# Cross-attention: units of four heads of a row's 256 tokens in place of eight heads of 128, and a row transposed and projected as a whole

### What is the reference?

```python
def _L0_xattn_ref(Q, K, V, mask, Wq, Wk, Wv, Wo):
    q = (Q @ Wq.T).reshape(b, s, H, DK).transpose(0, 2, 1, 3)
    k = (K @ Wk.T).reshape(b, -1, H, DK).transpose(0, 2, 1, 3)
    v = (V @ Wv.T).reshape(b, -1, H, DK).transpose(0, 2, 1, 3)
    score = jnp.einsum('bhqd,bhkd->bhqk', q, k) / jnp.sqrt(jnp.float32(DK))
    score = jnp.where(mask == 0, jnp.float32(1e-09), score)
    attn = jax.nn.softmax(score, axis=-1)
    out = jnp.einsum('bhqk,bhkd->bhqd', attn, v)
    return out.transpose(0, 2, 1, 3).reshape(b, s, d) @ Wo.T
...
x = x + _L0_attn_ref(_layernorm(x), ...)
x = x + _L0_xattn_ref(_layernorm(x), ctx_1024, ctx_1024, mask, Wq, Wk, Wv, Wo)
x = x + _L0_ffn_ref(_layernorm(x), router_w, w1, w2, w3)
```

### What was edited?

A unit holds heads 4s to 4s+3 of all 256 tokens. Its product with the values takes four matmuls of 256 columns in place of eight of 128. Both 128-token halves of a row are now transposed and projected by one step each (`turn_att`, `project`, `copy_attT`, `residual`), and the order of the side steps on PE, ACT and DVE is new: `project(b-1)` ends the iteration of row b, `residual(b-1)` comes in the next iteration behind `maxima(b+1, 1)`, the transpose of the next queries' input waits for it, and the queries are made one place earlier. The router's logits come an iteration later, and the zeroed buffers share space with `y`.

```diff
         def scores(b, s):
-            n, f = s // DT, s % DT
             i, U = b % 2, UPR * b + s
             if s == 0:
                 for loaded in q_stacked:
@@ -1485,9 +1488,11 @@
                     pe.wait_ge(loaded, 32 * (b // R) + 32)
             if U > 1:
                 pe.wait_ge(exped, U - 1)
-            for h in range(HU):
-                mm = pe.matmul(m.scores[s % 2][:, h, 0:KX], qs[i][:, f * HU + h, n * P:(n + 1) * P],
-                               ks[b // R % 2][:, f * HU + h, b % R, :], start=(h % 4 == 0), stop=False, skip_group_check=True)
+            for n in range(NT):
+                for h in range(UH):
+                    mm = pe.matmul(m.scores[s % 2][:, n * UH + h, 0:KX], qs[i][:, s * UH + h, n * P:(n + 1) * P],
+                                   ks[b // R % 2][:, s * UH + h, b % R, :], start=(h == 0), stop=False,
+                                   skip_group_check=True)
             mm.then_inc(scored, 1)
...
         def values(b, s):
-            f, U = s % DT, UPR * b + s
+            U = UPR * b + s
             if s == 0:
                 pe.wait_ge(v_in[b % 3], 16 * (b // 3) + 16)
             pe.wait_ge(turn_read, U + 1)
-            if f == 0 and U > 0:
+            if s % 2 == 0 and U > 0:
                 pe.wait_ge(out_copied, U // 2)
-            for h in range(HU):
-                j = h % 4
-                mm = pe.matmul(m.out[32 * j:32 * j + 32, 2 * f + h // 4, :], vx[b % 3][:, f * HU + h, :],
-                               probsT[s % 2][0:KX, h, :], start=True, stop=True, tile_position=(0, 32 * j),
-                               skip_group_check=True)
+            p = probsT[s % 2][0:KX].rearrange("k (n h) t -> k h n t", n=NT)
+            for h in range(UH):
+                mm = pe.matmul(m.out[32 * h:32 * h + 32, NT * (s % 2):NT * (s % 2) + NT, :], vx[b % 3][:, s * UH + h, :],
+                               p[:, h], start=True, stop=True, tile_position=(0, 32 * h), skip_group_check=True)
             mm.then_inc(valued, 1)
...
         def turn_back(b, n):
-            pe.wait_ge(out_copied, NT * b + n + 1)
+            pe.wait_ge(out_copied, 2 * b + 2)
             for g in range(4):
-                mm = pe.transpose(m.misc[:, g * P:(g + 1) * P], outT[n][:, g, :], m.ident[:])
+                mm = pe.transpose(m.misc[:, g * P:(g + 1) * P], outT[g // 2][:, NT * (g % 2) + n, :], m.ident[:])
             mm.then_inc(back_made, 1)
 
-        def turn_att(b, n):
-            pe.wait_ge(back_read, NT * b + n + 1)
+        def turn_att(b):
+            pe.wait_ge(back_read, NT * b + NT)
             for k in range(DT):
-                mm = pe.transpose(m.misc[:, k * P:(k + 1) * P], att[:, k * P:(k + 1) * P], m.ident[:])
+                for n in range(NT):
+                    mm = pe.transpose(m.misc[:, k * S + n * P:k * S + (n + 1) * P], att[:, n, k * P:(k + 1) * P],
+                                      m.ident[:])
             mm.then_inc(att_made, 1)
 
-        def project(b, n):
-            pe.wait_ge(att_read, NT * b + n + 1)
-            for k in range(DT):
-                mm = pe.matmul(m.misc[:, 0:D], attT[:, k, :], wo[:, k, :], start=(k == 0), stop=(k == DT - 1))
+        def project(b):
+            pe.wait_ge(att_read, b + 1)
+            for n in range(NT):
+                for k in range(DT):
+                    mm = pe.matmul(m.misc[:, n * D:(n + 1) * D], attT[:, k, n * P:(n + 1) * P], wo[:, k, :],
+                                   start=(k == 0), stop=(k == DT - 1))
             mm.then_inc(proj_made, 1)
...
         for b in range(NB):
             more, ahead, old, done = b < NB - 1, b < NB - 2, b > 0, b > 1
 
+            if b > 2:
+                logits(b - 3)
             scores(b, 1)
-            if old:
-                if b > 1:
-                    pe.wait_ge(proj_read, NT * (b - 1))
-                else:
-                    pe.wait_ge(q_read, 3)
-                turn_back(b - 1, 0)
             subtract_max(b, 0)
             if old:
                 turn(b - 1, 3)
+                values(b - 1, 2)
             if ahead:
-                if old:
-                    pe.wait_ge(back_read, NT * (b - 1) + 1)
+                if done:
+                    pe.wait_ge(proj_read, b - 1)
+                elif old:
+                    pe.wait_ge(q_read, b + 2)
                 turn_n(b + 2)
             elif not more:
                 turn_records(0)
-            if old:
-                values(b - 1, 2)
 
             scores(b, 2)
-            if old:
-                if ahead:
-                    pe.wait_ge(nT_read, b + 1)
-                elif not more:
-                    pe.wait_ge(records_read, 1)
-                turn_att(b - 1, 0)
+            if ahead:
+                queries(b + 2)
             subtract_max(b, 1)
-            turn(b, 0)
-            if ahead:
-                if old:
-                    pe.wait_ge(att_read, NT * (b - 1) + 1)
-                queries(b + 2)
             if old:
                 values(b - 1, 3)
-            if done:
-                turn_row(b - 2)
+            turn(b, 0)
 
             scores(b, 3)
             if old:
                 if ahead:
                     pe.wait_ge(q_read, b + 3)
-                project(b - 1, 0)
+                elif more:
+                    pe.wait_ge(proj_read, b - 1)
+                else:
+                    pe.wait_ge(records_read, 1)
+                turn_back(b - 1, 0)
             subtract_max(b, 2)
             turn(b, 1)
             values(b, 0)
             if old:
-                pe.wait_ge(proj_read, NT * (b - 1) + 1)
+                pe.wait_ge(back_read, NT * (b - 1) + 1)
                 turn_back(b - 1, 1)
-
             if done:
-                logits(b - 2)
+                turn_row(b - 2)
+
             if 4 <= b < NB and b % 2 == 0:
                 count(b // 2 - 2)
             if more:
                 scores(b + 1, 0)
             if old:
-                turn_att(b - 1, 1)
+                turn_att(b - 1)
             subtract_max(b, 3)
             turn(b, 2)
             values(b, 1)
             if old:
-                project(b - 1, 1)
+                project(b - 1)
...
-        def copy_attT(b, n):
-            act.wait_ge(att_made, NT * b + n + 1)
-            act.copy(attT[:], m.misc[:, 0:D].rearrange("p (k t) -> p k t", k=DT)).then_inc(att_read, 1)
+        def copy_attT(b):
+            act.wait_ge(att_made, b + 1)
+            if b > 0:
+                act.wait_ge(proj_made, b)
...
                 evacuate(b - 1, 3)
             if ahead:
                 copy_nT(b + 2)
+
+            if ahead:
+                copy_q(b + 2)
+            exponentials(b, 1)
+            if old:
+                copy_out(b - 1, 3)
+            evacuate(b, 0)
+            if ahead:
+                first_q(b + 2)
             if done:
                 apply_row_norm(b - 2)
 
-            if old:
-                copy_attT(b - 1, 0)
-            exponentials(b, 1)
-            evacuate(b, 0)
-            if ahead:
-                copy_q(b + 2)
-            if old:
-                copy_out(b - 1, 3)
-            if ahead:
-                first_q(b + 2)
+            exponentials(b, 2)
+            evacuate(b, 1)
 
             if done:
                 copy_bT(b - 2)
-            exponentials(b, 2)
-            evacuate(b, 1)
-
             if old:
-                copy_attT(b - 1, 1)
+                copy_attT(b - 1)
             exponentials(b, 3)
             evacuate(b, 2)
...
         def maxima(b, s):
-            n, U = s // DT, UPR * b + s
+            U = UPR * b + s
             sc = m.scores[s % 2][:, :, 0:KX]
             if s == 0:
                 dve.wait_ge(zero_done, b + 1)
             dve.wait_ge(scored, U + 1)
-            if s == 0 and b > 2:
+            if s == 1 and b > 2:
                 copy_logits(b - 3)
             if s == 0 and b > 4 and b % 2 == 1:
                 copy_counts((b - 5) // 2)
-            dve.copy_predicated(sc, zero[b % 2][:, n, :].unsqueeze(1).broadcast_to((P, HU, KX)),
-                                masked_score[:].unsqueeze(2).broadcast_to((P, HU, KX))).then_inc(masked, 1)
+            dve.copy_predicated(sc.rearrange("p (n h) k -> p n h k", n=NT),
+                                zero[b % 2].unsqueeze(2).broadcast_to((P, NT, UH, KX)),
+                                masked_score[:].unsqueeze(2).unsqueeze(3).broadcast_to((P, NT, UH, KX))).then_inc(masked, 1)
...
             dve.wait_ge(back_made, t + 1)
             step(dve.reciprocal(rec[:], sums[:, :, HD:HD + 1]))
-            if t > 0:
-                dve.wait_ge(att_made, t)
-            dve.tensor_tensor(att[:].rearrange("p (h d) -> p h d", d=HD), sums[:, :, 0:HD],
+            if b > 0:
+                dve.wait_ge(att_made, b)
+            dve.tensor_tensor(att[:, n, :].rearrange("p (h d) -> p h d", d=HD), sums[:, :, 0:HD],
                               rec[:].broadcast_to((P, H, HD)), ALU.mult).then_inc(back_read, 1)
```

(135 more changed lines are left out.)

### What did one profiled run look like?

One profiled execution on the slowest core, in us unless ns is written; L12 is line 12 of the kernel. 1 busy time (PEld: TensorE's weight loads), 2 busy tenths in 40 slices (PEclk: granted clock), 3 DMA queues, 4 the chain that ended last, 5 costly groups with the idle time before them and its releaser, 6 DMA issues.

```text
span 1250.0 us, 29954 instructions
## 1 busy us (share of the span) xinstructions
PE 1130.5 (90%) x11749; PEld 979.0 (78%) x11749; DVE 593.0 (47%) x1187; ACT 518.2 (41%) x833; POOL 542.7 (43%) x651
## 2 busy tenths in 40 slices
PE   3699999999999998899988989998879899999995
PEld 2578787878778776677767767797778899999995
DVE  1355656555555554788866877521322222222221
ACT  1355555554545554577766766521112111111110
POOL 6534344434434222243554644544554354444442
PEclk9799999999999999899998989999989999999998
DMA  7563534525261612466656653687777788888882
GB/s 205 140 168 86 150 105 104 146 65 159 72 163 50 176 45 68 115 171 178 138 122 147 128 151 108 158 254 172 206 139 226 204 217 241 245 230 237 249 230 50
DMA packets 207737, 194.29 MB, mean 155 GB/s; under 512 B 62746, under 2 KB 164863, under 8 KB 207600
## 3 DMA queue, kind: packets, MB, share of 16 engines
q1 hardware_dynamic: 189408, 170.86, 48.7%
q0 software_dynamic: 15840, 18.77, 9.0%
q10 hardware_dynamic: 2352, 2.75, 0.7%
HBM read 152.25 MB, written 40.08 MB: 154 GB/s over the span
## 4 chain that ended last, share of the span: by engine, by line
PE 29%; DMA 21%; DVE 3%; issue 3%; SPq 1%; ACT 1%; POOL 1%; POOLq 0%; DVEq 0%; ACTq 0%
DMA out<-y,slot_row 12%; PE ps_scores L1640 10%; PE ps_out L1658 5%; DMA out<-y,out_row 4%; PE ps_turn L1509 3%; DMA q_stack<-q_scr 2%; PE ps_misc L1541 2%; PE ps_out L1521 2%; PE ps_scores L1496 2%; DMA q_scr<-qp 2%; PE ps_misc L1462 1%; PE ps_scores L1489 1%; DMA k_stack<-k_scr 1%; DVE y L2102 1%; PE ps_misc L1529 1%
## 5 line engine op out<-in xcount | busy, mean ns | idle before, releaser
L1640 PEld LDWEIGHTS ps_scores<-xgT,w 128*128 128x128 f32 x2272 | 266.2, 193 | 5.8 <-issue 1.3
L1640 PE MATMUL ps_scores<-xgT,w 128*128 128x128 f32 x2272 | 267.5, 276 | 1.2 <-DVE gate L2096 0.5
L792 ACT ACTIVATE sa_probs<-ps_scores 128x1024 f32<-128x1024 f32 x128 | 131.0, 1023 | 152.8 <-PE ps_scores L521 152.7
L1861 ACT ACTIVATE silu<-ps_scores 128x512 f32<-128x512 f32 x71 | 42.4, 597 | 363.0 <-PE ps_scores L1640 363.0
L1658 PE MATMUL ps_out<-w2s,gate 128*128 x560 | 138.8, 392 | 22.3 <-DVE y L2102 22.3
L2096 DVE TENSOR_TENSOR gate<-ps_scores,silu 128x512 f32<-128x512 f32 x71 | 49.0, 690 | 181.1 <-ACT silu L1861 180.9
L1658 PEld LDWEIGHTS ps_out<-w2s,gate 128*128 128x128 f32 x560 | 103.8, 195 | 37.1 <-issue 25.0
L1391 POOL DMA_INDIRECT out<-y,out_row x46 | 72.9, 1584 | 124.3 <-DMA out<-y,out_row 70.8
L946 DVE TENSOR_REDUCE sa_rowmax<-ps_scores 128x8 bf16<-128x1024 f32 x64 | 78.3, 1224 | 78.1 <-PE ps_scores L507 78.1
L946 DVE TENSOR_REDUCE sa_rowmax<-ps_turn 128x8 bf16<-128x1024 f32 x64 | 78.3, 1224 | 56.5 <-PE ps_turn L512 55.8
L2102 DVE TENSOR_SCALAR y<-ps_out,slot_share 128x256 f32<-128x256 f32 x70 | 33.8, 483 | 141.9 <-DMA out<-y,slot_row 102.1
(11 more groups left out here) (265 smaller groups left out, 2084.5 us busy)
## 6 DMA issues: line engine op xcount, KB each, us to landing
w<-in_w1T SPq DMA_DIRECT2D x71, 512.0 KB, 4.4
w<-in_w3T SPq DMA_DIRECT2D x71, 512.0 KB, 5.7
q_stack<-q_scr SPq DMA_DIRECT2D x96, 128.0 KB, 2.7
qs<-w_scr SPq DMA_DIRECT2D x24, 256.0 KB, 4.2
ks<-w_scr SPq DMA_DIRECT2D x24, 256.0 KB, 3.9
k_stack<-k_scr SPq DMA_DIRECT2D x48, 120.0 KB, 3.3
w_scr<-wp SPq DMA_DIRECT2D x7, 768.0 KB, 3.7
q_scr<-qp SPq DMA_DIRECT2D x14, 384.0 KB, 4.2
```

What stands on the lines that cost most here:

```text
L792: act.activation(probs[s % 2][:], m.scores[s % 2][:], ACT.Exp, scale=SCALE).then_inc(exped, 1)
L1640: mm = pe.matmul(h_ps[r % 2][:, j, c, :], w13[r % 3][:, j, k, c * P:(c + 1) * P], xgT[r % 2][:, k, :], start=(k == 0), stop=(k == DT - 1))
```

### How long did it take before?

| | |
|---|---|
| median of 3 runs | 1242.88 us (1239.24 to 1245.53) |
| the profiled execution | 1251.77 us, span 1250.0 us |
| busy: PE, PEld, DVE, ACT, POOL | 90%, 78%, 47%, 41%, 43% |
| mean granted TensorE clock | 0.972 |

### What was expected?

TensorE was taken to bound most rows. Waits of 2.8 us less 1.0 us of work give +1.8 us a row; eight rows pay about +14 us, first and last return 3: +11 us, 1254 us, range 1234 to 1272.

### Did it help?

New time over old: 1.0185, so slower.

The changed kernel takes 1265.3 us (median of 10, 1259.59 to 1271.32) against 1243.3 us of the kernel before in the same comparison (median of 10): ratio 1.0185, 95% interval 1.0155 to 1.0214. It is slower by 22 us, where 11 us were forecast, and above the median of 1254 us that was predicted, though inside the range.

The account below looks back on a forecast made before the run.

Parts of the forecast that it names:

- the waits that the new order adds: Cross-attention rows: TensorE waits 1.5 us for the residual, 1.0 for the first division, 0.3 for the copy; 2.8 a row.
- the product with the values gets cheaper: Each of 64 units: eight double-length matmuls take 0.3 to 0.45 us, not 0.64; saves 13 to 20 us in all.
- the first and last rows return 3 us: First and last rows of the cross-attention: they lack the added waits and return about 3 us.
- eight rows that pay in full: Eight of the 12 rows that make queries: each gains 1.8 us net, about +14 us together.
- rows that wait for DMA absorb the loss: Four or so of the 12 rows that make queries already wait for DMA and absorb the added 1.8 us.
- The way to the other side: Cross-attention: earlier queries shorten DMA waits, added VectorE waits hide in the rest, product's saving stands: 1230 us; faster: chance 0.20.

### Why the prediction had the direction right and the size too small

**The main cause of the slowdown.** The new order puts VectorE's residual behind the mask and maximum of the next unit, and its first division behind another mask and maximum, while TensorE waits for both. Rows of the cross-attention that took 17.0 and 17.2 us in turn now take 19.4 and 19.6 us, with TensorE busy for about 17 us in both kernels. In the changed kernel TensorE waits 12 times for the residual, 16.0 us in total, 15 times for the division, 14.8 us, and 13 times for the copy ahead of the queries, 3.7 us. With the residual alone put ahead of the mask and maximum, the kernel took 1228.6 us instead of 1254.8, against 1224.7 us of the kernel before (interval of the ratio to it 1.0001 to 1.0083), and the cross-attention was 16.9 us shorter in the trace. That shows the residual's part. The division's part is only read from the waits: with the division put ahead as well, the kernel took 1231.1 us, because a wait for ScalarE's copy stood in its place.

**Step: the waits that the new order adds.** Forecast as 1.5, 1.0 and 0.3 us a row, 2.8 us in all. Measured were 1.33, 0.73 or 1.10, and 0.25 us, with 0.2 us more behind the shorter one, and rows 2.4 us longer. This step held, and it was read from durations alone: mask 1.21, maximum 1.16 and the whole residual (forecast as 0.7 us, measured 0.68) on VectorE, against the 1.7 us of work that TensorE was taken to have in that time (measured 2.0). The difference of its own numbers, 3.1 - 1.7, is 1.4 us and not the 1.5 us that it went on with, which is closer still.

**Step that failed: the product with the values gets cheaper.** Half as many matmuls of double length were forecast to take 0.3 to 0.45 us a unit in place of 0.64, 13 to 20 us in the whole, about 1.0 us a row. No row of the profile stood behind the 0.3 to 0.45 us. The product takes 0.64 us, as before. With it cut back to eight matmuls of 128 columns the kernel took 1253.3 us against 1254.8, and the product's busy time was 41.0 us against 40.7. So the number of instructions does not set the time here. What fits all the groups is the columns passed: 16 x 128 and 8 x 256 are the same 2,048 and pass in the same 0.57 us, and in the trace of the kernel before eight instructions of 128 and four of 256 (transposes and projection) both pass in 0.96 us. The Trainium skill, "TensorE: Matmul & The Clock Gate", section "Back-to-back issue gap", states for an isolated matmul a gap of the columns over 2.4 per ns plus 2.5 ns; an estimate from it is 112 ns for a pair of 128 and 109 ns for one of 256, and the equality of the two groups agrees with it, though the size does not (0.57 us is 36 ns an instruction of 128 and 71 ns of 256, with four column positions in use). For a sustained stream of weight loads and matmuls the same section states about 81 ns at 128 columns and 131 ns at 512, by which wide matmuls would be much cheaper a column; the two widths measured here show no such gain.

**What the missing saving does to the sum.** The forecast let eight rows pay 2.8 - 1.0 = 1.8 us, four absorb the loss because they wait for DMA anyway, and the first and last rows return 3 us. Without the saving the same sum is 8 x 2.8 = 22 us and nothing returned: the 22 us that were measured in the first comparison. That it meets them so exactly is partly luck, as the other terms were off in both directions. Row by row, from the faster trace of the kernel before (span 1222.0 us) to the first of the changed kernel:

| | forecast | measured |
|---|---|---|
| eight rows that pay in full | +14.4 us | +19.3 us |
| rows taken to absorb the loss (three long ones in this trace) | 0 | +2.0 us |
| the first of the twelve rows with queries, and the last two rows | -3 us | +3.4 us |
| sum | +11 us | +24.6 us |

The first and last rows return nothing, as there is no saving to return, and they wait for the division too.

**Step that was mis-sized: rows that wait for DMA absorb the loss.** Absorbing was right, its amount depends on the trace. Against the faster trace of the kernel before, with 4.3 us of waits for queries, the three long rows changed by +1.3, -1.1 and +1.8 us: nearly the forecast zero. Against the slower one, with 12.2 us of such waits (execution of 1251.8 us), the four long rows took 22.6, 22.6, 24.4 and 20.4 us and came to 20.7, 19.4, 19.4 and 21.2 us, 9.3 us less in all: they gained. In that trace a wait cost more than its length, as the mean granted clock of these rows was 0.86 to 0.92, at 0.50 in the first microseconds after the longest wait, and TensorE was busy for 18.3 to 19.2 us a row in place of 16.8. In the changed kernel the waits for queries are 1.1 and 1.5 us in two traces. Whether its longer rows or its earlier queries shorten them wasn't separated. The cross-attention is 12.5 us longer than in the slower trace and 24.6 us longer than in the faster one. The medians were 22 us apart in the first comparison and 30 us in the second.

**The way to the other side** (the DMA waits shrink and the rest hides in them) did come in part: they shrank. But it needed the product's saving, which isn't there.

**What stays open.** Moving the residual won 26 us by the medians and 20.6 us by the spans of two traces, where the wait that it removed was 16.0 us and the cross-attention became 16.9 us shorter; the rest wasn't resolved. Nor was the size of the division's part, and of the 8.3 us by which the cross-attention with the residual moved is still longer than in the faster trace of the kernel before.

### What carries over to other kernels?

When an order is written out by hand, ask for each operation what its engine does just before it, and add that to the wait of whoever needs the result: here 2.4 us of mask and maximum stood ahead of a residual of 0.7 us that TensorE was waiting for, and swapping the two took 16.9 of the 25 us away that the cross-attention had lost between the traces. Fewer and wider matmuls save nothing where the group's time already goes by its columns. Look for two groups of different widths in the trace at hand and compare the time from the start of each to the start of the next: here the kernel before had such a pair, 0.96 us both. Before waits in one trace are used as slack for a loss, take a second trace: here they were 12.2 us in one and 4.3 us in the other.

### What did the runs show that was not expected?

- A float32 product of 120 rows with 32 output columns a tile, on four positions of the array: eight instructions of 256 columns and sixteen of 128 both pass in 0.57 us (busy 40.7 and 41.0 us in the whole kernel), at a granted clock of 1.00.
- Taking away the wait for the division (14.6 us in total in the changed kernel, 17.6 us in the variant with the residual first) brought one of 11.1 us for ScalarE's copy at the next step. Only 0.2 us a row was won by moving the division.
- The waits for the queries in the same kernel were 12.2 us in one execution and 4.3 us in another, on separate comparisons. A wait of 5.2 us went with a row 7.4 us longer: the granted clock stood at 0.50 when TensorE began again.
